# Epsilon sums of a linear-attention kernel, made once for all batches instead of once per batch

## The chip, the cores and the metric

One core of one Trainium2 chip runs the whole program. The metric is device time in microseconds (us). The kernel before took 1305.76 us, the median of 3 runs (1304.03 to 1305.9).

## What is computed

A Performer attention layer and a sparse group attention layer, each with its residual and a layer norm, on x of 16 batches x 1024 rows x 256 columns, 16 heads of 16. The part that matters here is the random-feature attention:

```
dd = (x Wk + bk) D^-1/4 proj^T           # 64 features per head
kf = exp(dd - diag - max over ALL of dd) + 1e-4
qf = exp(dd_q - diag_q - rowmax) + 1e-4
out = qf (kf^T v) / (qf (sum of kf over rows))
```

The 1e-4 in kf and qf does not go through the exponentials. For kf it becomes a term that sums v over the rows of a batch. For qf it becomes a term that sums the context (kf^T v, and the row of sums beside it) over its 64 features: the same four columns for every row of a batch. These are the epsilon sums of the title, four columns of 128 per batch, called ssum: two for the numerator, two for the denominator.

## The kernel before, in words

The rows are cut into 32 chunks of 512, two to a batch. Two phases go over all chunks, with an order of instructions on each engine that is written out by hand; each engine waits for the others through counting semaphores.

**First phase** (keys; step1 on TensorE, VectorE and ScalarE, chunk c with the back half of chunk c - 1). TensorE: the two key projections (kproj), a 1-row matmul that turns the chunk's minimum around (cmin_row, L947), the first of four value projections (vproj 0), the spread of that minimum to all partitions and a transpose (scales, L953 and L954), the other three value projections, feature units 0 and 1 (L925), the squared norms (L985), the context sums (L998), feature units 2 and 3. VectorE, in its order: the remainder of the key projection's first half (low 0, L654; a value less its rounding to fp32r), the minimum over the row that cmin_row made (crow, L668), the remainder of the second half (low 1), the copy of the spread minimum (ncs, L674), the exponents of the values' weights (warg, L675), four products (L685), the maxima of units 0 and 1 (L660), a copy (dS, L693), the copy of the context (ctxs, L696), the maxima of units 2 and 3. ScalarE: the rounded keys (L455), the weights' exponential (L461), the squares (L467), the split of the next x, the exponentials of the units (L476). cxe counts finished copies of the context; TensorE's scales of the next chunk and its first work between the phases wait for it.

**Between the phases**: the output bias (L1048), the sums of v (L1056, svs), the scale of each chunk against the global maximum (fscale, L631 on ScalarE), the first query projection.

**Second phase** (queries; step2, 32 steps and a few to run out). Each step works on chunk c and, behind it, on the last parts of chunk c - 1, its norm, and pieces of the second layer for a whole batch. In every even step the context of one batch is prepared: ScalarE scales its two halves (kcopy), GpSimd adds them and the term of svs (context), TensorE transposes the result into bank MB (k1, L1218), VectorE masks it into ctxS and denS (k1, four instructions of L740). Then TensorE multiplies ctxS and denS by a column of 1e-4 (k2, L1226) behind the first half of the pair products (pairs 0), and VectorE copies the four columns to ssum (k2, L747). Behind k2 in TensorE's order stand a spread of the second layer's output (f6, L1255), the second half of the output projection (y 1, L1142), the second half of the pair products (pairs 1, L1110 and L1114) and numerator and denominator (numden, L1128). VectorE then adds the residual (bz 1, L841), takes the norms' statistics (L848 and L829), and begins the next step with the maximum of its first unit (rowmax, L753). numden of an even step waits for k2d, the count of copies to ssum, as does the transpose of the pooled rows (pl2).

At the start SP issues the loads that the first chunk waits for, and GpSimd's queue those of weights that are needed later.

Of the kernel before, what the change touches and what calls it, by code (L numbers as in the profile page):

```python
# [28 lines left out]
ALU = mybir.AluOpType  # L29
ACT = mybir.ActivationFunctionType  # L30
AX = mybir.AxisListType.X

P = 128
B, S, E = 16, 1024, 256
H, D, M = 16, 16, 64
EH = E // P
CH = 512
T = CH // P
NC = B * S // CH
CPB = S // CH  # L40
# [4 lines left out]
EPS = 1e-4  # L45
# [8 lines left out]
def performer_kernel(nc, x, xt, wq, wk, wv, wvs, wo, proj, cols, rows, fq, fk, fv, fo, consts, out):  # L54
    ctx = ExitStack()
    with ctx:
        def sb(name, shape, dt=F32):
            return ctx.enter_context(nc.sbuf_tensor(name, shape, dt))

        def sem(name):  # L60
            return ctx.enter_context(nc.semaphore(name))

        bank = ctx.enter_context(nc.psum_tensor("bank", [P, 8, 512], F32))
# [23 lines left out]
        expand = sb("expand", [P, S // P, P], F32R)  # L87
        ones1 = sb("ones1", [1, P])
        epscol = sb("epscol", [P, 1])
# [14 lines left out]
        ctxs = sb("ctxs", [P, NC, E])  # L104
# [13 lines left out]
        fscale = sb("fscale", [P, NC])  # L118
        xsb = sb("xsb", [P, EH, B])
        svs = sb("svs", [P, B, 4])  # L120
# [5 lines left out]
        ctxS = sb("ctxS", [P, EH, P])  # L126
        denS = sb("denS", [P, EH, P])
        ssum = sb("ssum", [P, 4])
        e2 = [sb(f"e2_{i}", [P, 4, CH]) for i in range(EH)]
        oT = sb("oT", [P, EH, CH])  # L130

        ef_rows = [e[:].rearrange("p t (a e) -> p (t a) e", e=E) for e in ef]
        X1 = [ef_rows[0][:, 0:8, :], ef_rows[0][:, 8:16, :]]
# [31 lines left out]
            xHd xLd kp kHd sqd kLd dTr dTd dd negd ed cmd crr crd cbd wargd wd vr vd cxr cxe xsd  # L165
            nst fsc sc1 sc2 xsbd svr svd comb
            aqp aqH aqsq aqL add amx abr abH abL bwr axr
            kcp kcs kcd k1r k1d k2r k2d
            bdd be bnr bln brc brt bru bna bot byr bz bst bve bve0 brs brs0 bx1 plr pld p2r p2d
            f1r f1q f1d f2r f2m f2s f2e f2t f2n f2a f3r f3d f4r f4d f5r f5d f5l f6r f6z f6st f6ve f6ve0 f6rs f6rs0 f6o gsum""".split()  # L170
        s = {n: sem(n) for n in names}
# [65 lines left out]
        KB, VB, FB, SB, XB = 0, 2, 4, 6, 7  # L237
        UNIT_PAIR = [FB, KB, VB, FB]
        CB = 384
        QB, NB, DN, TB, MB = 0, 4, 5, 6, 7  # L240
# [81 lines left out]
        def _(pl):  # L322
            pl.dma_start(colsb[:], cols).then_inc(s["c_load2"], 16)
            pl.dma_start(sel_in, consts[8]).then_inc(s["c_load2"], 16)
            pl.dma_start(wos[:], wo).then_inc(s["c_load3"], 16)
            pl.dma_start(bvrep[:], rows[0]).then_inc(s["c_load3"], 16)
            pl.dma_start(bo2[:], rows[1]).then_inc(s["c_load3"], 16)
# [311 lines left out]
        def _(dve):  # L639
# [12 lines left out]
            def low(c, g):  # L652
                dve.wait_ge(s["kHd"], 2 * c + g + 1)
                dve.scalar_tensor_tensor(kL[:, g, :], bank[:, KB + g, :], colsb[:, 2 + g:3 + g],  # L654
                                         kH[:, g, :].bitcast(F32), ALU.add, ALU.subtract).then_inc(s["kLd"], 1)
# [5 lines left out]
                                  ALU.max, negate=True).then_inc(s["negd"], 1)  # L661

            def step1(c, par, front=True, back=True):
                if front:
                    low(c, 0)
                if back:
                    dve.wait_ge(s["crr"], c)
                    dve.tensor_reduce(crow[:], bank[96:97, SB, P:2 * P], AX, ALU.min).then_inc(s["crd"], 1)  # L668
                if front:
                    low(c, 1)  # L670
                if back:

                    dve.wait_ge(s["cbd"], c)
                    dve.tensor_copy(ncs[:, bass.ds(c - 1, 1)], bank[:, XB, CB:CB + 1])  # L674
                    dve.scalar_tensor_tensor(  # L675
                        warg[:].rearrange("p (t h) -> p t h", h=H),
                        bank[:, XB, 256:384].rearrange("p (t h) -> p t h", h=32)[:, :, 0:H],
                        bank[:, XB, CB:CB + 1],
                        negc[1 - par][:].unsqueeze(2).to_broadcast([P, T, H]),
                        ALU.subtract, ALU.add).then_inc(s["wargd"], 1)  # L680
                    for t in range(T):
                        if t == 0:
                            dve.wait_ge(s["wd"], c)
                        dve.wait_ge(s["vr"], 2 * (c - 1) + t // 2 + 1)
                        dve.tensor_tensor(  # L685
                            vw[:, t, :, 0:D],
                            bank[:, VB + t // 2, (t % 2) * E:(t % 2 + 1) * E].rearrange("p (h d) -> p h d", d=D),
                            vw[:, t, :, D:2 * D], ALU.mult).then_inc(s["vd"], 1)
                if front:
                    maximum(c, par, 0)  # L690
                    maximum(c, par, 1)
                    dve.wait_ge(s["dTr"], c + 1)
                    dve.tensor_copy(dS[:], bank[:, SB, 0:P]).then_inc(s["dTd"], 1)  # L693
                if back:
                    dve.wait_ge(s["cxr"], c)
                    dve.tensor_copy(ctxs[:, c - 1, :], bank[:, XB, 0:E]).then_inc(s["cxe"], 1)  # L696
                if front:
                    maximum(c, par, 2)
                    maximum(c, par, 3)
                    dve.wait_ge(s["negd"], T * c + T)  # L700
                    dve.tensor_reduce(cmin[:], negc[par][:], AX, ALU.min).then_inc(s["cmd"], 1)
# [18 lines left out]
            def query(n, par, o):  # L720
# [9 lines left out]
            dve.tensor_scalar(svs[:].rearrange("p b g -> p g b"),  # L730
                              bank[:, MB, 0:4 * B].rearrange("p (g b) -> p g b", b=B),
                              colsb[:, 6:7], EPS, ALU.add, ALU.mult).then_inc(s["svd"], 1)

            def k1(b):

# [6 lines left out]
                                          ALU.mult).then_inc(s["k1d"], 1)  # L742

            def k2(b):
                dve.wait_ge(s["k2r"], b + 1)
                need(dve, "bna", 4 * b)
                dve.tensor_copy(ssum[:], bank[:, MB, 0:4]).then_inc(s["k2d"], 1)  # L747

            def rowmax(c, t):

# [103 lines left out]
            def step2(i, r):  # L854
# [32 lines left out]
                if k.ctx is not None:  # L887
                    k2(k.ctx)
# [22 lines left out]
        def _(pe):  # L911
# [130 lines left out]
                query(0, 0, 0, 0)  # L1042
                query(0, 0, 0, 1)

            pe.wait_ge(s["c_load3"], 16 * 8)
            pe.wait_ge(s["cxe"], NC)
            for g in range(EH):
                last = pe.matmul(bank[:, FB, 0:E], bvrep[:, g, :], wos[:, g, :], start=g == 0, stop=g == EH - 1)  # L1048
# [5 lines left out]
            for q in range(4):  # L1054
                for g in range(EH):
                    last = pe.matmul(bank[:, MB, q * B:(q + 1) * B], wvsum[:, g, q * P:(q + 1) * P], xsb[:, g, :],  # L1056
                                     start=g == 0, stop=g == EH - 1)
# [160 lines left out]
                    last = pe.transpose(bank[:, MB, g * P:(g + 1) * P], ctxb[:, g * P:(g + 1) * P], ident[:])  # L1218
                last.then_inc(s["k1r"], 1)

            def k2(b):

                pe.wait_ge(s["k1d"], 4 * (b + 1))
                for n, m in enumerate((ctxS, denS)):
                    for g in range(EH):
                        last = pe.matmul(bank[:, MB, 2 * n + g:2 * n + g + 1], m[:, g, :], epscol[:],  # L1226
                                         start=True, stop=True)
                last.then_inc(s["k2r"], 1)

            def f5(b):  # L1230

# [27 lines left out]
            def step2(i, r):  # L1259
                k = Step(i, r)  # L1260
                c, par = k.c, k.par
                ci = 2 * i + r // 2
                if k.a:
                    query_unit(c, par, 0)
                    query_unit(c, par, 1)
                    query_unit(c, par, 2)
                if k.b:
                    numden(c - 1, 1)
                if k.a:
                    query_unit(c, par, 3)  # L1270
                if k.p:
                    pl1(c - 2, k.x1, par, k)
                if k.f3 is not None:
                    f3(k.f3)
                if k.a:
                    bias(c, k)
                if k.p:
                    pl2(c - 2, k)
                if k.q:
                    query(k.n, k.npar, k.ni, 0)  # L1280
                if k.f3 is not None:
                    f4(k.f3, c - 2 if k.p else None)
                if k.q:
                    query(k.n, k.npar, k.ni, 1)
                if k.f3 is not None:
                    f5(k.f3)
                if k.f1 is not None:
                    f1(k.f1)
                if k.b:
                    y(c - 1, 0, k.a)  # L1290
                if k.f3 is not None:
                    f6(k.f3, 0, k)
                if k.ctx is not None:
                    k1(k.ctx, k.f3)
                if k.f6 is not None:
                    f6(k.f6, 2, k)
                if k.a:
                    pairs(c, par, ci, 0, k.q)
                if k.ctx is not None:
                    k2(k.ctx)  # L1300
                if k.f3 is not None:
                    f6(k.f3, 1, k)
                if k.f6 is not None:
                    f6(k.f6, 3, k)
                if k.b:
                    y(c - 1, 1, k.a)
                if k.f1 is not None:
                    f2(k.f1)
                if k.a:
                    pairs(c, par, ci, 1, k.q)  # L1310
                    if k.f3 is not None:
                        pe.wait_ge(s["f6z"], 4 * k.f3 + 1)
                    if k.f6 is not None:
                        pe.wait_ge(s["f6z"], 4 * k.f6 + 3)
                    numden(c, 0, k.ctx, k.b)
# [76 lines left out]
```

## Time and profile before

| | |
|---|---|
| median of 3 runs | 1305.76 us |
| profiled execution, its own time | 1304.94 us |
| its span (first to last instruction) | 1303.1 us |
| TensorE busy, share of the span | 88% |
| VectorE, ScalarE, GpSimd | 67%, 59%, 32% |
| first phase, about | 17 to 455 us |
| second phase, about | 463 to 1303 us |
| granted TensorE clock, mean | 0.965 |

The span lies inside the time of the profiled execution; the difference, 1.84 us, is start and end around it. Engines: PE is TensorE's matmuls, PEld its weight loads, DVE VectorE, ACT ScalarE, POOL GpSimd, SP the engine that issues most transfers. In a row of the timeline the bracket at the end tells how long the engine stood idle before the instruction and what ended that. The chain of waits is followed back from the last instruction of the program: a piece on it is time that the program waited for.

### The profile page before, as it was taken

To read this page: it belongs to the slowest core of one execution; us is meant where nothing else is said; L and a number is where in the kernel's file an instruction comes from. 1 tells how busy PE (TensorE), PEld (TensorE's weight loads), DVE (VectorE), ACT (ScalarE), POOL (GpSimd) and SP (SyncE) were. 2 spreads that over 40 slices of the span, in tenths; PEclk is the share of its full clock that TensorE was granted. 3 is DMA by queue.
4 is the path that set the end of the run, shared out by engine and by line. 5 is a ranking of instruction groups with operands and counts; after the bars stand their busy time and mean duration, and the time that the engine had idled before them with its cause. 6 is when DMAs were issued, how large, how long until landed. Compare 5 with 4: busy or idle time off the path is not lost.

```text
span 1303.1 us, 35222 instructions
## 1 busy us (share of the span) xinstructions
PE 1140.4 (88%) x14100; PEld 826.6 (63%) x14100; DVE 875.1 (67%) x1800; ACT 764.8 (59%) x1240; POOL 418.0 (32%) x451
## 2 busy tenths in 40 slices
PE   2999999999999878989899989989899989989862
PEld 2888888888888755656556656656556655656541
DVE  2666767676666536577777777777777776777733
ACT  3666766666666435565655656665655665665520
POOL 3121211212121013234344344344344344344324
PEclk9999999999999889999999999999999999999965
DMA  6424242433333322213222322322222322321001
GB/s 210 147 99 145 97 141 100 133 108 129 112 125 117 114 88 70 96 56 97 102 88 86 111 87 90 106 87 94 101 87 93 102 87 85 110 87 60 7 33 65
DMA packets 59053, 128.58 MB, mean 99 GB/s; under 512 B 4080, under 2 KB 45552, under 8 KB 50816
## 3 DMA queue, kind: packets, MB, share of 16 engines
q1 hardware_dynamic: 58304, 125.79, 28.8%
q0 software_dynamic: 704, 2.17, 0.4%
q8 instruction: 31, 0.51, 0.2%
q14 instruction: 14, 0.11, 0.0%
HBM read 73.42 MB, written 54.53 MB: 98 GB/s over the span
## 4 chain that ended last, share of the span: by engine, by line
PE 52%; DVE 26%; issue 11%; POOL 5%; ACT 4%; DMA 2%; SPq 1%; ACTq 0%; DVEq 0%; POOLq 0%
PE bank L925 9%; PE bank L1142 8%; DVE stab L753 6%; PE bank L1128 6%; PE bank L998 5%; PE bank L914 4%; PE bank L916 3%; PE bank L915 3%; DVE negc L660 3%; DVE bst L848 3%; PE bank L1177 2%; DVE bst L829 2%; PE bank L1110 2%; DVE vw L790 2%; POOL ef L387 2%
## 5 line engine op out<-in xcount | busy, mean ns | idle before, releaser
L925 PE MATMUL bank<-pbH,kq 64*128 64x256 f32 x2048 | 228.2, 297 | 39.5 <-DVE stab L753 33.8
L925 PEld LDWEIGHTS bank<-pbH,kq 64*128 64x128 f32 x2048 | 171.8, 186 | 110.8 <-DVE stab L753 68.1
L551 ACT ACTIVATE e<-bank 128x1024 f32<-128x1024 f32 x128 | 124.1, 1021 | 145.1 <-PE bank L1114 145.1
L476 ACT ACTIVATE ef<-bank,negc 128x1024 f32<-128x1024 f32 x128 | 142.8, 1116 | 75.2 <-DVE negc L660 74.2
L753 DVE TENSOR_REDUCE stab<-bank 128x16 f32<-128x1024 f32 x128 | 153.1, 1215 | 29.5 <-PE bank L925 29.5
L660 DVE TENSOR_REDUCE negc<-bank 128x1 f32<-128x1024 f32 x128 | 150.7, 1219 | 15.3 <-PE bank L925 14.9
L925 PE MATMUL bank<-pbN,kq 64*128 64x256 f32 x1024 | 145.0, 279 | 0.0
L1142 PE MATMUL bank<-wos,oT 128*128 128x256 f32 x512 | 126.1, 390 | 2.3 <-POOL oT L368 2.3
L368 POOL TENSOR_TENSOR oT<-vw 128x512 f32<-128x512 f32 x64 | 82.1, 1282 | 106.1 <-DVE vw L790 55.3
L337 POOL COPY xsum<-xsp 128x2 f32 (+1 forms) x32 | 5.9, 184 | 339.1 <-ACT xHL L448 339.1
L1142 PEld LDWEIGHTS bank<-wos,oT 128*128 128x128 f32 x512 | 95.6, 194 | 21.4 <-POOL oT L368 6.4
L722 DVE SCALAR_TENSOR_TENSOR kq<-bank,colsb,kq 128x512 fp32r<-128x512 f32 x64 | 48.1, 751 | 86.9 <-ACT kq L504 86.9
L925 PEld LDWEIGHTS bank<-pbN,kq 64*128 64x128 f32 x1024 | 98.0, 187 | 0.0
L354 POOL TENSOR_TENSOR rstd<-rstd,mhalf 128x4 f32<-128x4 f32 x32 | 32.4, 1013 | 184.2 <-DVE rstd L814 184.2
L1128 PE MATMUL bank<-e,denS 128*32 128x512 f32 x512 | 72.5, 639 | 19.5 <-DVE vw L790 19.5
L580 ACT ACTIVATE ef<-ef,nmr,rstd 128x256 f32<-128x256 f32 x128 | 69.3, 589 | 33.2 <-POOL ef L387 22.3
L654 DVE SCALAR_TENSOR_TENSOR kq<-bank,colsb,kq 128x512 fp32r<-128x512 f32 x64 | 48.1, 751 | 53.8 <-ACT kq L455 52.8
L914 PE MATMUL bank<-wvH,xHL 128*128 128x256 f32 x256 | 79.2, 309 | 0.0
L504 ACT ACTIVATE kq<-bank,colsb 128x512 fp32r<-128x512 f32 x64 | 44.0, 688 | 55.0 <-PE bank L916 55.0
L348 POOL TENSOR_TENSOR xr<-xs,bo 128x1024 f32<-128x1024 f32 x32 | 76.2, 2382 | 0.0
L338 POOL TENSOR_TENSOR xHL<-xs,xHL 128x1024 fp32r<-128x1024 f32 x32 | 76.1, 2378 | 0.1
L914 PE MATMUL bank<-xHL,wkH 128*128 128x512 f32 x128 | 54.3, 424 | 22.0 <-POOL xHL L338 21.8
(161 smaller groups left out, 2669.8 us busy)
## 6 DMA issues: line engine op xcount, KB each, us to landing
xsplit<-xHL SPq DMA_DIRECT2D x32, 1024.0 KB, 4.8
xHL<-xsplit SPq DMA_DIRECT2D x32, 1024.0 KB, 4.9
xs<-in_xt SPq DMA_DIRECT2D x32, 512.0 KB, 5.6
xs<-in_x SPq DMA_DIRECT2D x32, 512.0 KB, 6.0
out<-ef SPq DMA_DIRECT2D x16, 1024.0 KB, 9.1
bias_rows<-bhl SPq DMA_DIRECT2D x32, 128.0 KB, 1.7
bst<-bias_rows SPq DMA_DIRECT2D x128, 16.0 KB
wvsum<-in_wvs POOLq DMA_DIRECT2D x1, 512.0 KB, 6.9
```

The costliest lines, as they stand in the source:

```text
L338: pl.tensor_tensor(xL[par].rearrange("p a n -> p (a n)"), xs[par][:].rearrange("p t e -> p (t e)"), xH[par].rearrange("p a n -> p (a n)"). ...
L348: pl.tensor_tensor(xr[par][:], xs[par][:], bo2[:].unsqueeze(1).to_broadcast([P, T, E]), ALU.add).then_inc(s["axr"], 1)
L368: pl.tensor_tensor(oT[:, g, :], nrec[g], rden[g], ALU.mult).then_inc(s["bot"], 1)
L476: act.activation(ef[par][:, t, :].rearrange("p (g e f) -> p e g f", g=EH, e=2), bank[:, b:b + 2, :].rearrange("p e (g f) -> p e g f", g=EH ...
L551: act.activation(e2[g][:, 2 * jj:2 * jj + 2, :], bank[:, 2 * jj:2 * jj + 2, :], ACT.Exp).then_inc(s["be"], 1)
L580: act.activation(dst[:, half * T + t, :], z[:, t, :], ACT.Identity, bias=nmr[:, t:t + 1], scale=rstd[:, t:t + 1]).then_inc(s["bx1"], 1)
L660: dve.tensor_reduce(negc[par][:, t:t + 1], bank[:, b:b + 2, :].rearrange("p e f -> p (e f)"), AX, ALU.max, negate=True).then_inc(s["negd"], 1)
L753: dve.tensor_reduce(stab[:, t].rearrange("p (g w e h) -> p w e g h", w=2, e=2, h=4)[:, 0], bank[:, b:b + 2, :].rearrange("p e (g h m) -> p ...
L914: pe.matmul(dst, wH, vH, start=start, stop=False)
L925: last = pe.matmul(bank[:, b + e, cols_], k_[h_, g, rows_], p_[h_, :], start=n == 0, stop=n == 2)
L1128: last = pe.matmul(bank[32 * j:32 * j + 32, bk, :], m[:, g, 32 * j:32 * j + 32], e2[g][:, j, :], start=True, stop=True)
L1142: last = pe.matmul(bank[:, Y_BANK[n], (t % 2) * E:(t % 2 + 1) * E], oT[:, g, t * P:(t + 1) * P], wos[:, g, :], start=g == 0, stop=g == EH - 1)
```

## The change

The row sums of the context (over the 64 features) are taken in the first phase, chunk by chunk, by one more instruction of VectorE behind the context's copy, from the same bank; cxe now counts that one. Between the phases VectorE scales these sums by fscale, adds the two chunks of a batch and the term of svs (times 64): three small instructions. In step 0 of the second phase four matmuls with a constant 0/1 matrix (perm, 128 x 4 x 128) put the sums of all 16 batches into the order that is needed, in 64 columns of bank MB, and one instruction of VectorE multiplies them by 1e-4 into ssall. In each even step TensorE's k2 is gone, and VectorE copies the batch's four columns from ssall to ssum, without a wait for TensorE. The constant is loaded at the start, on GpSimd's queue, into a buffer that is free until then. In the first phase, crow stands ahead of low 0 in VectorE's order, where it stood between low 0 and low 1.

```diff
+        perm = e2[1][:, 0, :].rearrange("p (a n) -> p a n", a=4)
...
             pl.dma_start(sel_in, consts[8]).then_inc(s["c_load2"], 16)
+            pl.dma_start(perm[:], consts[9]).then_inc(s["c_load3"], 16)
...
             def step1(c, par, front=True, back=True):
-                if front:
-                    low(c, 0)
                 if back:
                     dve.wait_ge(s["crr"], c)
                     dve.tensor_reduce(crow[:], bank[96:97, SB, P:2 * P], AX, ALU.min).then_inc(s["crd"], 1)
                 if front:
+                    low(c, 0)
                     low(c, 1)
...
                     dve.wait_ge(s["cxr"], c)
-                    dve.tensor_copy(ctxs[:, c - 1, :], bank[:, XB, 0:E]).then_inc(s["cxe"], 1)
+                    dve.tensor_copy(ctxs[:, c - 1, :], bank[:, XB, 0:E])
+                    dve.tensor_reduce(csum[:, c - 1, :], bank[:, XB, 0:E].rearrange("p (q m) -> p q m", m=M), AX,
+                                      ALU.add).then_inc(s["cxe"], 1)
...
+            dve.wait_ge(s["fsc"], 1)
+            dve.wait_ge(s["cxe"], NC)
+            dve.tensor_tensor(csum[:], csum[:], fscale[:].unsqueeze(2).to_broadcast([P, NC, 4]),
+                              ALU.mult).then_inc(s["css"], 1)
+            dve.wait_ge(s["css"], 1)
+            cs2 = csum[:].rearrange("p (b k) q -> p b k q", k=CPB)
+            dve.tensor_tensor(bsum[:], cs2[:, :, 0, :], cs2[:, :, 1, :], ALU.add).then_inc(s["cst"], 1)
+            dve.wait_ge(s["cst"], 1)
+            dve.wait_ge(s["svd"], 1)
+            dve.scalar_tensor_tensor(bsum[:], svs[:], float(M), bsum[:], ALU.mult, ALU.add).then_inc(s["csd"], 1)
...
             def k2(b):
-                dve.wait_ge(s["k2r"], b + 1)
+                if isinstance(b, int) and b == 0:
+                    dve.wait_ge(s["csr"], 1)
+                    dve.tensor_scalar(ssall[:].rearrange("p b n g -> p n b g"),
+                                      bank[:, MB, E:E + 4 * B].rearrange("p (n b g) -> p n b g", n=2, g=EH), EPS, None,
+                                      ALU.mult).then_inc(s["csa"], 1)
+                    dve.wait_ge(s["csa"], 1)
                 need(dve, "bna", 4 * b)
-                dve.tensor_copy(ssum[:], bank[:, MB, 0:4]).then_inc(s["k2d"], 1)
+                dve.tensor_copy(ssum[:], ssall[:, bass.ds(b, 1), :, :].rearrange(
+                    "p a n g -> p (a n g)")).then_inc(s["k2d"], 1)
...
-            pe.wait_ge(s["c_load3"], 16 * 8)
+            pe.wait_ge(s["c_load3"], 16 * 9)
...
-            def k2(b):
-
-                pe.wait_ge(s["k1d"], 4 * (b + 1))
-                for n, m in enumerate((ctxS, denS)):
-                    for g in range(EH):
-                        last = pe.matmul(bank[:, MB, 2 * n + g:2 * n + g + 1], m[:, g, :], epscol[:],
-                                         start=True, stop=True)
-                last.then_inc(s["k2r"], 1)
+            def eps_sums():
+
+                pe.wait_ge(s["csd"], 1)
+                pe.wait_ge(s["k1d"], 4)
+                for n in range(2):
+                    for i_ in range(EH):
+                        last = pe.matmul(bank[:, MB, E + n * 2 * B:E + (n + 1) * 2 * B], perm[:, 2 * n + i_, :],
+                                         bsum[:].rearrange("p b (g i) -> p i b g", i=2)[:, i_], start=i_ == 0,
+                                         stop=i_ == 1)
+                last.then_inc(s["csr"], 1)
...
-                if k.ctx is not None:
-                    k2(k.ctx)
+                if isinstance(c, int) and c == 0:
+                    eps_sums()
```

## Rows read from the trace of the kernel before

**Rows 1.** Chain of waits, first phase, one chunk: start, us on the chain, what.

```profile
208.77 0.30 DVE crow L668
...
211.97 1.66 PE bank L925 x24
...
216.06 0.93 PE bank L925 x10
```

**Rows 2.** Timeline of that chunk: start us, us, engine, line, instruction.

```profile
203.07 0.42 DVE L696 COPY ctxs<-bank 128x256 f32 x1 [0.76 <-PE bank L998]
203.87 2.36 DVE L660 TENSOR_REDUCE negc<-bank 128x1 f32<-128x1024 f32 x2 [0.37 <-PE bank L925]
...
207.41 0.38 PE L947 MATMUL bank<-ident,cmin 128*1 128x128 f32 x2
...
207.99 0.75 DVE L654 SCALAR_TENSOR_TENSOR kq<-bank,colsb,kq 128x512 fp32r<-128x512 f32 x1 [1.57 <-ACT kq L455]
...
209.09 0.75 DVE L654 SCALAR_TENSOR_TENSOR kq<-bank,colsb,kq 128x512 fp32r<-128x512 f32 x1
...
209.21 0.35 PE L953 MATMUL bank<-crow,ones 1*128 1x1 f32 x2 [0.51 <-DVE crow L668]
...
209.49 0.33 PE L954 MATMUL bank<-ident,dS 128*128 128x128 f32 x1
...
209.94 0.16 DVE L674 COPY ncs<-bank 128x1 f32 x1
...
211.35 1.25 ACT L467 ACTIVATE sq<-bank,colsb 128x512 f32<-128x512 f32 x2
```

**Rows 3.** Waits over the whole span: who, for whom, us in total, times, longest.

```profile
PE bank L953 <- DVE crow L668: 15.1, 30, 0.5
```

**Rows 4.** Durations of VectorE's reductions by line, ns min/median/max.

```profile
L660 DVE TENSOR_REDUCE negc<-bank x128: 1214/1215/1227, 28.9 to 443.6; 128x1 f32<-128x1024 f32 x128
...
L770 DVE TENSOR_REDUCE mx<-bank x16: 682/682/685, 551.9 to 1273.6; 128x8 f32<-128x512 f32 x16
```

**Rows 5.** Chain of waits, second phase, k2 of two even steps.

```profile
766.62 0.99 PE bank L1226 x8
...
863.38 1.05 PE bank L1226 x8
```

**Rows 6.** Timeline of the first of these steps.

```profile
766.74 1.94 ACT L551 ACTIVATE e<-bank 128x1024 f32<-128x1024 f32 x2 [2.47 <-PE bank L1114]
...
767.48 0.49 PE L1255 MATMUL bank<-og,expand 128*128 128x256 f32 x2
...
769.73 0.69 DVE L841 TENSOR_TENSOR ef<-xr,bank 128x512 f32<-128x512 f32 x1 [1.03 <-PE bank L1142]
```

**Rows 7.** Waits over the whole span, TensorE's k2 for VectorE's masks.

```profile
PEld bank L1226 <- DVE denS L740: 6.4, 14, 0.5
```

**Rows 8.** Waits of the first 22 us, ScalarE.

```profile
ACT expand L440 <- DMA ef<-in_const_expand: 10.3, 1, 10.3
```

**Rows 9.** Window in that stretch: busy time of the engines; PEclk, DMA share, GB/s.

```profile
12.00:14.00 2.00, 0.00 (x0) 0.00 (x0) 0.00 (x0) 0.00 (x0) 0.00 (x0) 1.00 1.04 367
```

**Rows 10.** Timeline between the phases.

```profile
455.48 1.10 PE L1048 MATMUL bank<-wos,bvrep 128*128 128x256 f32 x4 [0.62 <-DVE ctxs L696]
...
455.94 0.20 DVE L718 TENSOR_TENSOR xsb<-xsum 128x32 f32<-128x32 f32 x1
...
463.22 0.31 ACT L631 ACTIVATE fscale<-ncs,nstab 128x32 f32<-128x32 f32 x1
...
464.47 4.66 DVE L753 TENSOR_REDUCE stab<-bank 128x16 f32<-128x1024 f32 x4 [1.30 <-PE bank L925]
```

**Rows 11.** Chain of waits: numerator and denominator of two even steps.

```profile
653.11 3.62 PE bank L1128 x16
...
776.72 1.92 PE bank L1128 x16
```

**Rows 12.** Window inside the first of them; the granted clock is third from the end.

```profile
654.00:655.00 1.00, 1.00 (x12) 0.37 (x8) 0.97 (x4) 1.00 (x3) 0.00 (x0) 0.50 0.00 0
```

More of the change, by code:

```diff
@@ L128, in performer_kernel @@
         ssum = sb("ssum", [P, 4])
+        csum = sb("csum", [P, NC, 4])
+        bsum = sb("bsum", [P, B, 4])
+        ssall = sb("ssall", [P, B, 2, EH])
         e2 = [sb(f"e2_{i}", [P, 4, CH]) for i in range(EH)]
         oT = sb("oT", [P, EH, CH])
+        perm = e2[1][:, 0, :].rearrange("p (a n) -> p a n", a=4)
         ef_rows = [e[:].rearrange("p t (a e) -> p (t a) e", e=E) for e in ef]
@@ L167, in performer_kernel @@
             aqp aqH aqsq aqL add amx abr abH abL bwr axr
-            kcp kcs kcd k1r k1d k2r k2d
+            kcp kcs kcd k1r k1d k2d css cst csd csr csa
             bdd be bnr bln brc brt bru bna bot byr bz bst bve bve0 brs brs0 bx1 plr pld p2r p2d
@@ L1368 @@
         nhones[r, g, 16 * g + r // D] = -0.125
+    perm = np.zeros((P, 4, P), f32)
+    for n in range(2):
+        for i in range(2):
+            for d in range(D):
+                for q in range(4):
+                    perm[32 * q + D * n + d, 2 * n + i, 32 * q + D * i + d] = 1
     pool = np.zeros((P, 32), f32)
@@ L1379 @@
     made = dict(ident=ident, negident=-ident, hones=hones, nhones=nhones, pool=pool, pmask=pmask, hmask=hmask,
-                expand=expand, sel=sel)
+                expand=expand, sel=sel, perm=perm)
     for n, v in made.items():
```

## The prediction

> **What bounds the kernel now.** I read the page first, for the two phases; then the chain of waits in each of them, to see which line stands on it; then the timeline of one period, to see what every instruction of that period waits for; then the table of waits, for how often a pattern repeats.
>
> In the first phase the chain goes once round for each chunk: the maxima of units 2 and 3, the exponential of unit 3, the rounded keys on ScalarE, low 0 and crow on VectorE, scales on TensorE, and from there TensorE without a gap through units 0 and 1 up to the next unit 2 [rows 1]. What to see there: crow is on it although it is a short instruction, because it stands behind low 0, which waits for ScalarE. Its own input, the row of cmin_row, is there from 207.79 (207.41 + 0.38); it starts at 208.77 [rows 1, 2]. TensorE waits 0.51 us for it in this chunk and 15.1 us in 30 chunks [rows 2, 3]. A second path runs beside that one: low 0, crow, low 1, ncs, the weights' exponential, the squares. The squares end at 212.60 (211.35 + 1.25) and unit 1 starts at 212.80, half way through the 24 matmuls that begin at 211.97 [rows 1, 2]. So that path has at most 0.20 us of slack against TensorE's, and both have to get shorter.
>
> In the second phase the chain takes in k2's matmuls of 15 of the 16 even steps, all but step 0: 0.99 us in 6 steps, 1.05 us in 9, of which one of each kind is shown [rows 5]. In the 9 the masks of k1 come on the chain ahead of them.
>
> **The sum is made against** the profiled execution: 1304.94 us, its span 1303.1 and 1.84 us around it. That is 0.8 us under the median of 1305.76; savings worked out there are taken off the median.
>
> **crow ahead of low 0.** crow can start at 207.82 (207.79, and 0.03 us as between neighbours here) and end at 208.12. low 0 starts at 208.15 where it started at 207.99, because VectorE works in order: the move costs low 0 0.16 us. Then low 1 follows low 0 directly. Before, crow stood between them and each of the three began 0.03 us after the end of the one ahead (207.99 + 0.75 = 208.74, crow 208.77; its end 209.07, low 1 209.09) [rows 1, 2]. Two neighbours elsewhere overlap instead: two maxima of 1.215 us take 2.36 us together, 0.07 us less than their sum [rows 2, 4]. So low 1 starts at 208.15 + 0.68 = 208.83, and ncs can start at 209.51, 0.43 us earlier than its 209.94 [rows 2]. Its other input, the transpose, ends at 209.82 (209.49 + 0.33) and comes 0.51 us earlier with TensorE, at 209.31, in time. All on the second path moves by 0.43, TensorE's path by up to 0.51. The bounds per chunk are these: without the overlap low 1 starts at 208.93 and ncs at 209.71, a gain of 0.23; with the slack of the squares in full the gain is TensorE's 0.51. I take 0.43, as the rows for neighbours without crow between them are the nearest. Over 30 chunks: 12.9 us, ends 6.9 and 15.3.
>
> The Trainium skill (VectorE: DVE Perf Modes, The DRAIN you can't avoid) says that the next instruction does not start before the pipe of the one ahead is empty; by that low 1 would have no overlap, and this term would be the lower end. The same page (Two Vector instructions with no wait between them) lets an instruction start earlier unless it is held, among other reasons because it reads PSUM from another group of 32 partitions than the last reader of PSUM; crow reads partition 96, the others partition 0. The rows show both spacings, so I go by them.
>
> **csum.** One more reduction, 128x256 to 128x4, from PSUM, per chunk. Reductions of 1024 and 512 columns take 1.215 and 0.682 us [rows 4], that is 1.04 ns a column, so 256 columns take 0.42 us. It stands between the context's copy (ends 203.49) and the maximum of unit 2, which starts at 203.87 after 0.37 us of waiting for TensorE [rows 2]. With the overlap of 0.07 on both sides VectorE is free at 203.77: hidden, with 0.10 us to spare. These times move together, since copy and unit 2 both follow the context sums. Cost 0; if the cover were gone, 0.42 us a chunk, 12.6 us in 30. Behind csum waits cxe; the scales of the next chunk come 6 us later, so nothing there. After the last chunk it is exposed: TensorE's first work between the phases waits for the copy [rows 10], so 0.35 us (0.42 less the overlap); bounds 0 and 0.42. I count 0.4.
>
> **k2 out of the second phase.** TensorE goes from the pair products straight to the spread (L1255 at 767.48), y 1, pairs 1 and numden. The chain loses 0.99 us in 6 steps and 1.05 in 9: 5.9 + 9.5 = 15.4 us [rows 5]. What is late next? bz 1 at 769.73 had waited 1.03 us for y 1 [rows 6], so it starts earlier by all of it; VectorE loses its wait for k2 as well. Pairs 1 needs the exponentials that end at 768.68 (766.74 + 1.94) [rows 6]; the end of y 1 moves from 769.7 to 768.7, the same moment, so ScalarE takes over only by hundredths. From bz 1 the chain stays on VectorE into the next step, so the gain is carried on. Bounds: TensorE also stood idle ahead of k2 for the masks, 6.4 us in 14 steps [rows 7], which could come on top, 21.8; half, if another engine takes over, 7.7. The ssum copy stays, now without TensorE ahead of it; it is done long before numden.
>
> **One-time work.** The constant is 256 KB more in the stretch in which ScalarE waits 10.3 us for a load on SP's queue [rows 8]. The transfers are saturated there, share 1.04 at 367 GB/s [rows 9]; 0.262 MB at that rate is 0.7 us, if all of it comes ahead of that load. It stands in GpSimd's queue ahead of the weights, not in SP's; one issue more there delays only loads needed hundreds of us later. Cost 0.7, bounds 0 and 1.4. The three small instructions on VectorE begin when fscale is there, at 463.53; at 0.20 to 0.30 us each they end by 464.4, and rowmax starts at 464.47 on TensorE's word [rows 10]: 0, at most 0.5 without the cover. Queued behind that wait is rowmax alone. Step 0's four matmuls are as many as k2's there, which were off the chain, and its two more instructions on VectorE come ahead of an idle stretch: 0, at most 1.
>
> **The sum:** -12.9 - 15.4 + 0.4 + 0.7 = -27.2 us: 1277.7 for the profiled execution, 1278.5 for the median.
>
> **Rivals.** (1) *No overlap of low 0 and low 1.* For it: every neighbour of crow shows a gap. Against: the pair of maxima. First phase -6.9: 1284.5. The Trainium skill (VectorE: DVE Perf Modes, The DRAIN you can't avoid) would have this one. (2) *The first phase gains nothing*, because csum is exposed (a start 0.1 us later than reckoned eats its cover) or the minimum's row comes too late. Against: the waits of 0.37 and of 15.1 us are there in every chunk [rows 2, 3]. 12.6 us less: 1291. (3) *Half of k2's time comes back* as waits of TensorE for the exponentials. For: they end within 0.05 us of where y 1 will. Against: bz 1 and VectorE do not wait for them. 7.7 us less: 1286. (4) *Slower, by the clock.* In one of the steps numerator and denominator took 3.62 us instead of 1.92 [rows 11], at a granted clock of 0.50, the lower of the two levels, 1.2 GHz [rows 12]; TensorE had run at full clock and had just waited for VectorE. It fell so 4 times in the second phase. Taking matmuls out could let it fall more often: each fall costs 1.70 us, so from 16 more falls on (27.2 / 1.70) the change is no gain, and with one in each of the 28 other steps it is 20 us slower, 1326. Against: the gap of k2 closes and the work around it moves together, so TensorE's busy share does not drop.
>
> The Trainium skill (TensorE: Matmul & The Clock Gate, Part 1) says that the slow clock is the default and activity releases it, which is the reason to hold (4) possible; the rows show the falls but not what brings them.
>
> **How the numbers follow.** The forecast gets 0.58, its own range 1273 (upper end of the first phase, some of the idle time ahead of k2) to 1283; (1) 0.14, (2) 0.12, (3) 0.12, (4) 0.04. From 1272 to 1289 all but (2), (4) and some tail are in, about 0.8. A measurement of this kernel can tell about 0.2%, 2.6 us, from no change. All cases but (4) are far below that: faster 0.94, same 0.02 (a middling form of (4)), slower 0.04.
>
> **What would show it.** First phase: 12.7 us from unit 2 to unit 2 where it is 13.15; no wait of L953 for crow; low 1 0.68 us behind low 0; the maximum of unit 2 still waiting a little for TensorE behind csum. Second phase: L1255 directly behind the pair products; bz 1 1 us closer to them. At the start ScalarE's wait 0.7 us longer. Wrong would be: a wait of TensorE or VectorE of the removed length at a new place, csum ending after unit 2, or more falls of the clock.

## The result and the profile after

The changed kernel took 1310.57 us (median of 8 runs, 1309.15 to 1322.29), the kernel before 1305.47 us beside it (8 runs, 1302.59 to 1306.86): ratio 1.0064, interval 1.0034 to 1.0095. Slower by 0.6%, where 1278.5 us had been forecast. The profiled execution took 1322.29 us, its span is 1320.5 us, the mean granted clock 0.940. It is the longest of the eight, 11.7 us above their median, so the losses read from it below may be larger than those of a middling run.

**What came as forecast.** The timeline of VectorE in one chunk of the first phase, with the first matmuls of unit 2 on TensorE, to be held against [rows 2] (start, us, engine, line, instruction, count, idle time before it and what ended it):

```profile
203.62 0.29 DVE L671 TENSOR_REDUCE crow<-bank 1x1 f32<-1x128 f32 x1 [1.42 <-PE bank L969]
203.95 1.41 DVE L659 SCALAR_TENSOR_TENSOR kq<-bank,colsb,kq 128x512 fp32r<-128x512 f32 x2
205.27 0.15 DVE L678 COPY ncs<-bank 128x1 f32 x1
...
211.32 0.39 PE L947 MATMUL bank<-pbH,kq 64*128 64x256 f32 x2
...
211.55 0.42 DVE L700 COPY ctxs<-bank 128x256 f32 x1 [0.84 <-PE bank L1020]
211.89 0.41 DVE L701 TENSOR_REDUCE csum<-bank 128x256 f32 x1
212.34 2.35 DVE L665 TENSOR_REDUCE negc<-bank 128x1 f32<-128x1024 f32 x2
```

crow now waits for its own row on TensorE and no longer for ScalarE. The two remainders take 1.41 us together, 0.75 + 0.75 less an overlap of 0.09. csum ends at 212.30 (211.89 + 0.41) and the maxima of units 2 and 3 start at 212.34. That is 1.02 us behind the first matmul of unit 2, where it was 1.03 before (203.87 in [rows 2], less 202.84 here):

```profile
202.84 0.39 PE L925 MATMUL bank<-pbH,kq 64*128 64x256 f32 x2
```

So in this chunk csum does not delay the maxima, though it fills almost all of VectorE's wait for TensorE. From the first copy of the context to the last, 31 intervals, the first phase takes 395.8 us (46.0 to 441.8); before it was 411.4 (43.5 to 454.9).

In the second phase k2 is gone from the step, to be held against [rows 6]. The timeline of TensorE and VectorE in one even step after:

```profile
705.59 0.41 PE L1136 MATMUL bank<-bst,selq 4*128 4x512 f32 x4
705.93 0.51 PE L1279 MATMUL bank<-og,expand 128*128 128x256 f32 x2
706.27 1.89 PE L1164 MATMUL bank<-wos,oT 128*128 128x256 f32 x8
...
706.30 0.16 DVE L768 COPY ssum<-ssall 128x4 f32 x1
```

The spread of f6 (L1279) follows the pair products directly.

**What came beside it.** The same timeline, TensorE alone, from the end of that step on:

```profile
710.39 1.04 PE L1150 MATMUL bank<-e,ctxS 128*32 128x512 f32 x8
715.14 0.58 PE L947 MATMUL bank<-pbH,kq 64*128 64x256 f32 x2 [3.71 <-issue]
715.52 0.42 PE L947 MATMUL bank<-pbN,kq 64*128 64x256 f32 x2
715.73 0.42 PE L947 MATMUL bank<-pbH,kq 64*128 64x256 f32 x2
718.16 0.58 PE L947 MATMUL bank<-pbH,kq 64*128 64x256 f32 x2 [2.02 <-issue]
...
720.04 1.04 PE L947 MATMUL bank<-pbH,kq 64*128 64x256 f32 x4
...
722.07 1.93 PE L1150 MATMUL bank<-e,denS 128*32 128x512 f32 x8
```

TensorE stops twice, for 3.71 and 2.02 us, and the releaser is "issue": no semaphore, no other engine. The place is the back edge of the loop in which TensorE runs its second phase. The loop's body holds four steps and is run through six times, so there are five back edges. Behind the stop eight matmuls of L1150 take 1.93 us; ahead of it eight of the same line take 1.04. The table of waits (us in total, times, longest), from 490 to 1240 us:

```profile
PEld bank L947 <- issue: 40.3, 18, 4.6
...
PE bank L947 <- issue: 26.7, 10, 3.7
```

Ten stops, two for each back edge, 26.7 us. The chain of waits goes through them; start, us, what:

```profile
710.53 1.03 ACT e L556
711.56 3.58 issue
715.14 1.01 PE bank L947 x6
716.15 2.02 issue
718.16 2.29 PE bank L947 x18
```

What moved in that time is in the DMA queues between 720 and 1120 us (packets, MB, share of 16 engines):

```profile
q1 hardware_dynamic: 22319, 35.34, 26.9%
q8 instruction: 33, 0.54, 0.5%
```

q8 carries instructions: 33 packets of 16 KB in 400 us. Its row in the whole page was 31 packets before and is 76 after. The trace of before has no packet of that queue from 720 to 1120 us: its loop was fetched in the first pass, which ends at about 721 us, and then stayed.

From the first maximum of a unit in the second phase (rowmax) to the last, the changed kernel takes 778.2 us (454.7 to 1232.9); before it was 753.7 (464.5 to 1218.2).

### The profile page after: what moved, and what is told of

It is laid out like the page before. It is cut to its first block, busy times and chain, and to the rows that moved or that the text cites. A ratio compares the mean times of both kernels' runs of the same rounds, so it can differ in the third digit from the quotient of the medians.

```text
span 1320.5 us, 35061 instructions
## 1 busy us (share of the span) xinstructions
PE 1154.3 (87%) x13980; PEld 828.7 (63%) x13980; DVE 879.1 (67%) x1836; ACT 764.8 (58%) x1240; POOL 418.3 (32%) x452
## 4 chain that ended last, share of the span: by engine, by line
PE 67%; DVE 19%; issue 6%; POOL 4%; ACT 3%; DMA 1%; SPq 1%; DVEq 0%; ACTq 0%; POOLq 0%
PE bank L947 12%; PE bank L936 8%; PE bank L1164 7%; PE bank L937 6%; PE bank L938 6%; PE bank L1150 6%; DVE stab L775 6%; PE bank L1020 5%; PE bank L1132 3%; DVE bst L870 2%; PE bank L1199 2%; DVE bst L851 2%; DVE vw L812 2%; PE bank L1279 2%; DVE vw L806 2%
## 5 line engine op out<-in xcount | busy, mean ns | idle before, releaser
L947 PE MATMUL bank<-pbH,kq 64*128 64x256 f32 x2048 | 241.5, 308 | 61.6 <-DVE stab L775 28.9
L947 PEld LDWEIGHTS bank<-pbH,kq 64*128 64x128 f32 x2048 | 180.0, 195 | 139.4 <-DVE stab L775 64.8
L947 PE MATMUL bank<-pbN,kq 64*128 64x256 f32 x1024 | 149.2, 287 | 0.0
L728 DVE SCALAR_TENSOR_TENSOR kq<-bank,colsb,kq 128x512 fp32r<-128x512 f32 x64 | 48.1, 751 | 91.5 <-ACT kq L509 91.5
L947 PEld LDWEIGHTS bank<-pbN,kq 64*128 64x128 f32 x1024 | 102.6, 196 | 0.0
L1150 PE MATMUL bank<-e,denS 128*32 128x512 f32 x512 | 77.6, 681 | 16.8 <-DVE vw L812 16.8
L359 POOL TENSOR_TENSOR rstd<-rstd,mhalf 128x4 f32<-128x4 f32 x32 | 32.4, 1014 | 171.3 <-DVE rstd L836 171.3
L1150 PE MATMUL bank<-e,ctxS 128*32 128x512 f32 x512 | 74.6, 657 | 0.0
```

Source lines behind the costliest of these rows:

```text
L947: last = pe.matmul(bank[:, b + e, cols_], k_[h_, g, rows_], p_[h_, :], start=n == 0, stop=n == 2)
L1150: last = pe.matmul(bank[32 * j:32 * j + 32, bk, :], m[:, g, 32 * j:32 * j + 32], e2[g][:, j, :], start=True, stop=True)
```

## The experiments

**Two theories.** *Place*: instructions reach TensorE in blocks of 256, a packet of 16 KB each. The body of the loop has 1712 instructions now, 1746 before, and by where it begins it lies in 7 blocks or in 8; with 8 it is fetched again in each pass. The loop began at instruction 5627 of TensorE's program, 251 past a multiple of 256, and lay in 7 blocks; it begins at 5580 now, 204 past one. An unknown number of instructions ahead of the program, taken to be the runtime's, shifts both alike. The two counts of a pass, 1712 and 1746, are those of TensorE's records between two back edges. The begins are counted in the program, and no trace shows them; an error that both share would go into the shift. *Rivals*: the loss is in the change's own operations (crow's move, the sums, step 0), or the padding of the test helps by its delay.

The Trainium skill (Runtime: NRT & Kernel Launch, Instruction fetch mechanics) says that TensorE holds 2048 instructions, refilled in blocks of 16 KB or 256 instructions, and that a taken branch to code outside the current window of two blocks stalls until it is fetched. The rows agree in the size of a packet and in the stall behind the branch, 2.5 to 3.7 us at the five back edges here. They differ in the window: the loop of before is some 7 blocks long, and no packet came for its back edges between 720 and 1120 us. An estimate from the 2048 instructions that the Trainium skill (the same section) gives, eight blocks, would let a loop in 8 stay as well; the 76 packets say that it did not.

**Moving the loop.** The edit does nothing but take up room: two waits on a semaphore that has long been reached make one instruction.

```diff
             pe.wait_ge(s["bo_done"], 1)
+            for _ in range(94):
+                pe.wait_ge(s["sc1"], 2)
             run_steps(pe, step2)
```

With 94 waits, that is 47 instructions, the changed kernel's loop begins where that of before began. With 60 instructions the loop of *before* leaves its place.

> The changed kernel with 47 more instructions on TensorE (waits for a count long reached) ahead of its second loop, so that the loop begins at the same place of TensorE's instruction stream as in the kernel before; no order, no work is altered. Theory 'place' (the loop's instructions now lie over one 16 KB block too many and are fetched again in each pass): the 5 stalls at the loop's back edge (2.5 to 3.7 us and again 2.0 to 2.6 us each) are gone, instruction packets fall from 76 to about 31, and the time is what the prediction's sum gave, 1278 to 1282 us. Rival 'order' (TensorE stalls there because k2 no longer stands in its queue): stalls stay, 1309 us or up to 2 us more for the added waits. Rival 'clock' (the falls of the clock are the cause, not a consequence): stalls or not, the granted clock stays at 0.94 to 0.95 and the time above 1300 us.

Measured: 1274.09 us (1268.97 to 1276.2), ratio to before 0.9761 (0.9732 to 0.9791).

> The kernel before with 60 more such waits ahead of the same loop, nothing else: the loop is moved to a place where it lies over 8 blocks of 256 instructions instead of 7 if the boundaries are where theory 'place' needs them. Theory 'place': stalls of about 5 us at each back edge as in the changed kernel, about 76 instruction packets, 25 to 45 us slower than the kernel before, 1330 to 1350 us. Rivals 'order' and 'clock': 1305 to 1308 us, as no work is altered.

Measured: 1318.62 us (1308.79 to 1325.82), ratio 1.0099 (1.0054 to 1.0143). The same kind of padding speeds one kernel up and slows the other down, so it is not the delay. The loss, 14.1 us, was smaller than the 25 to 45 expected.

At the back edge that answers to the one above, the timeline of the changed kernel with 47 instructions:

```profile
703.67 1.04 PE L1150 MATMUL bank<-e,ctxS 128*32 128x512 f32 x8
704.64 0.39 PE L947 MATMUL bank<-pbH,kq 64*128 64x256 f32 x2
704.87 0.28 PE L947 MATMUL bank<-pbN,kq 64*128 64x256 f32 x2
704.99 0.40 PE L947 MATMUL bank<-pbH,kq 64*128 64x256 f32 x4
```

No gap. Its DMA queues from 720 to 1120 us have no row of q8:

```profile
q1 hardware_dynamic: 24316, 37.98, 28.5%
```

The windows of 13 us behind three back edges of the changed kernel (busy us and count of each engine; the granted clock is third from the end):

```profile
714.00:727.00 13.00, 9.60 (x72) 5.58 (x72) 5.63 (x6) 3.17 (x6) 3.58 (x2) 0.61 0.01 3
818.00:831.00 13.00, 9.20 (x92) 5.74 (x96) 6.69 (x7) 3.68 (x7) 3.60 (x2) 0.74 0.01 3
921.00:934.00 13.00, 8.88 (x96) 5.73 (x96) 6.80 (x8) 3.68 (x7) 3.61 (x2) 0.74 0.01 3
```

and behind the same three back edges with 47 instructions:

```profile
703.50:716.50 13.00, 11.09 (x123) 6.92 (x116) 10.35 (x22) 8.86 (x17) 6.15 (x5) 1.00 0.15 51
798.00:811.00 13.00, 10.90 (x122) 6.73 (x115) 10.34 (x23) 8.97 (x17) 6.14 (x5) 1.00 0.13 44
894.50:907.50 13.00, 10.90 (x122) 6.88 (x115) 10.36 (x22) 8.80 (x17) 6.15 (x5) 1.00 0.11 39
```

Behind the stops the clock stands partly at the lower level (1.2 GHz), and without the stops it stays at the upper (2.4 GHz) in these stretches. From the first rowmax to the last the two kernels differ by 40.7 us (778.2 - 737.5), 8.1 for each back edge, of which 5.3 are the stops (26.7 / 5). The falls can account for the 2.8 that remain: a mean clock of 0.74 over 13 us is 6.8 us at half the clock ((1 - 0.74) x 13 / 0.5), in which TensorE does 3.4 us less work if it is busy throughout. The windows from the first rowmax to the last, the changed kernel without and with the 47 instructions, show the same for all of it:

```profile
454.70:1232.90 778.20, 685.52 (x6218) 436.64 (x6218) 543.18 (x1178) 447.14 (x771) 303.65 (x329) 0.95 0.26 86
450.70:1188.20 737.50, 663.83 (x6218) 424.77 (x6219) 541.85 (x1178) 447.32 (x772) 304.43 (x329) 0.98 0.27 90
```

The same 6218 matmuls keep TensorE busy 21.7 us longer (685.52 - 663.83), 4.3 for each back edge, at a lower mean clock. Both figures are upper estimates. No run has the stops without the falls, so the split between the two is reckoned and not measured.

**The period of 256, and where it turns.** The same edit with other counts.

> The changed kernel with 25 instructions of nothing ahead of TensorE's second loop. Its body of 1712 instructions then begins at instruction 5605 of TensorE's program, 229 past a multiple of 256. Theory place (the body must lie within 7 blocks of 256 instructions, counted from a start that the runtime's own instructions ahead of the program shift by some 5 to 51): still 8 blocks if that shift is under 27, then 1300 to 1325 us, some 70 packets of instructions in the whole execution and stalls of 2 to 4 us at each back edge; 7 blocks if the shift is 27 or more, then 1270 to 1277 us and 31 packets. Rival (any delay or padding of TensorE ahead of the loop helps, by its shift against the other engines): about half of what 47 instructions gave, 1290 us, with no tie to the packets.

Measured: 1279.76 us (2 runs, 1277.88 to 1281.64), 31 packets and no stop: 7 blocks, so the shift is 27 or more. The time is 2.8 us above what *place* expected and 10 below what the rival did.

> The changed kernel with 100 instructions of nothing ahead of TensorE's second loop: the body begins at instruction 5680, 48 past a multiple of 256. Theory place: 7 blocks if the runtime's shift is 32 or less, then 1270 to 1280 us and about 31 packets of instructions; 8 blocks if it is over 32, then 1300 to 1325 us. With the run of 25 instructions at least one of the two must be fast, both only for a shift of 27 to 32. Rival (padding helps by its delay): 1274 us or a little less or more, whatever the shift, and the same for 175 and 303 instructions, each later by what the padding itself takes.

Measured: 1285.48 us (2 runs), 49 packets, two stops of L947 for "issue", 7.9 us. The time lies in neither range of *place*. By the packets the loop is in 8 blocks, so the shift is over 32, but not every pass fetches, and *place* had not expected that.

> The changed kernel with 175 instructions of nothing ahead of TensorE's second loop: the body begins at instruction 5755, 123 past a multiple of 256, so with any shift from 5 to 51 it ends in the eighth block. Theory place: 1300 to 1330 us, 60 to 80 packets of instructions, stalls at the back edges. Rival (padding helps by its delay): 1274 to 1285 us.

Measured: 1303.55 us (8 runs, 1299.95 to 1310.76), 76 packets, one stop at each of the five back edges. The packets and stops are as *place* expected. That the time falls into its range is luck: some 14 us of it are the padding's own price (128 instructions more than 47, at the 0.11 us each of the next run), which the expectation had not counted.

> The changed kernel with 303 instructions of nothing (47 and one whole block of 256) ahead of TensorE's second loop: the body begins at instruction 5883, 251 past a multiple of 256, as with 47. Theory place: as fast as with 47 apart from what the padding itself takes, 1274 to 1288 us, about 32 packets of instructions, and no stall at the back edges. Rival (delay): the same as with 175 instructions plus the price of 128 more, so not faster than that run.

Measured: 1303.99 us (8 runs, 1296.22 to 1307.88). In time this missed what *place* expected, and it is what the rival had asked for. The trace says why. The waits of the stretch between the phases, 430 to 490 us:

```profile
PEld bank L947 <- issue: 27.3, 1, 27.3
PE bank L947 <- issue: 26.6, 1, 26.6
```

The 303 instructions themselves stop TensorE for 26.6 us ahead of the loop; I had priced them too low. The first rowmax comes at 478.8 us where it came at 450.7 with 47: 28.1 us for 256 instructions, 0.11 us each. In the loop there is nothing of that: 739.7 us from the first rowmax to the last, and 32 packets, one more for 256 instructions more, none of them between 820 and 1120 us. So a whole block of padding changes nothing for the loop.

> The changed kernel with 245 instructions of nothing ahead of TensorE's second loop: the body begins at instruction 5825, 193 past a multiple of 256. Theory place, with the runtime's shift of 33 to 51 that the runs with 25 and 100 leave: the body lies in 8 blocks and its first block ends 12 to 30 instructions behind the back edge (it ends 1 to 19 behind it in the changed kernel, 82 to 100 behind it with 175), so each pass should stall twice, at the start and again some instructions later, about as in the changed kernel: from the first row maximum to the last 765 to 780 us, where the changed kernel's profile has 778, that with 175 instructions 754 and that with 47 737; about 76 packets of instructions; in all 1320 to 1345 us with the padding. Rival (one stall for each pass wherever the body lies, and the larger loss of the changed kernel is chance): 750 to 758 us and one stall of 3 us for each pass.

Measured: 1324.55 us (2 runs), 77 packets, 769.0 us from the first rowmax to the last, ten stops, two for each back edge. One of the pairs in its timeline:

```profile
929.32 0.39 PE L947 MATMUL bank<-pbH,kq 64*128 64x256 f32 x2 [2.88 <-issue]
929.54 0.28 PE L947 MATMUL bank<-pbN,kq 64*128 64x256 f32 x2
929.66 0.40 PE L947 MATMUL bank<-pbH,kq 64*128 64x256 f32 x4
929.89 0.29 PE L947 MATMUL bank<-pbN,kq 64*128 64x256 f32 x2
930.01 0.27 PE L947 MATMUL bank<-pbH,kq 64*128 64x256 f32 x1
932.20 0.59 PE L947 MATMUL bank<-pbH,kq 64*128 64x256 f32 x3 [1.92 <-issue]
```

Here 11 matmuls lie between the two stops, in the changed kernel 6 (2 + 2 + 2, at 715.14 to 715.73). A matmul and its weight load are two instructions: 22 against 12, so the second stop came 10 instructions later. The loop began 11 earlier in its block (193 against 204). So the second stop stands at a fixed place against the blocks, to be taken for the end of the loop's first block. With the runs of 25 and 100 this fits a shift of about 40 (204 + 40 + 12 = 256; 193 + 40 + 22 = 255), worked out from these rows; they leave out the few register and semaphore instructions at the loop's head, and the shift is smaller by as many.

All runs of the loop's place together. "Stops" are the waits of TensorE's matmuls for "issue" at the loop's first line, 490 to 1240 us; the last column is from the first rowmax to the last in the profiled execution:

| kernel, instructions added | begin past 256 | packets | stops, us | rowmax to rowmax, us |
|---|---|---|---|---|
| changed, 25 | 229 | 31 | none | 736.5 |
| changed, 47 | 251 | 31 | none | 737.5 |
| changed, 303 | 251 | 32 | none | 739.7 |
| changed, 100 | 48 | 49 | 2, 7.9 | 740.8 |
| changed, 175 | 123 | 76 | 5, 14.0 | 753.8 |
| changed, 245 | 193 | 77 | 10, 22.6 | 769.0 |
| changed, none | 204 | 76 | 10, 26.7 | 778.2 |
| before, none | 251 | 31 | none | 753.7 |
| before, 60 | 55 | 58 | 3, 11.5 | 768.0 |

Each back edge that stops for a fetch goes with 9 packets more: 45 for five (76 - 31; with 245 instructions, where the program is longer by a block as with 303, 77 - 32), 18 for two (49 - 31), 27 for three (58 - 31). That is one packet more than the loop's 8 blocks. With 100 instructions the stops of 7.9 us cost only 3.3 us against 47 (740.8 - 737.5), so a stop is not always lost in full.

**The change's own parts.** crow's move alone, in the kernel before, whose loop it leaves in place:

```diff
             def step1(c, par, front=True, back=True):
-                if front:
-                    low(c, 0)
                 if back:
                     dve.wait_ge(s["crr"], c)
                     dve.tensor_reduce(crow[:], ...)
                 if front:
+                    low(c, 0)
                     low(c, 1)
```

> The kernel before with the move in the first phase alone (the minimum ahead of low 0). TensorE's stream is word for word that of before, so no theory expects stalls in the second phase. The prediction's term: 0.43 us a chunk in 30 chunks, 12.9 us (1292.5 us); the trace of the changed kernel, 13.15 - 12.68 = 0.47 us a chunk, has 14 us. If low 0 and low 1 overlapped only in the presence of csum: 7 us.

Measured: 1288.44 us (1287.75 to 1289.44), ratio 0.9881 (0.9864 to 0.9897): 16.1 us under the 1304.49 beside it, more than the 12.9 to 14 expected. The first phase takes 395.2 us from the first copy of the context to the last, 16.2 less.

The rest of the change alone: crow where it was (the edit reversed), with the 47 instructions.

> The changed kernel with the loop at the old place (47 waits) and with the minimum back between low 0 and low 1: csum, the sums between the phases and k2's removal alone. Theory 'place': 15 us of k2's removal less 2 us at the start and between the phases, and csum hidden or nearly so (up to 3 us, as its cover was reckoned at 0.10 us): 1291 to 1296 us. Rival 'order': above 1315 us.

Measured: 1288.23 us (1284.14 to 1292.76), ratio 0.9872 (0.9834 to 0.9909): 16.3 us less, a gain 2.8 us larger than the 1291 to 1296 us expected; two of the four runs lie near 1284 and two above 1292. The first phase is as before (410.9 us); from the first rowmax to the last it takes 737.8 us where before took 753.7. The two parts add up to 32.4 us, and together (47 instructions) they gave 30.4.

csum left out:

```diff
-                    dve.tensor_copy(ctxs[:, c - 1, :], bank[:, XB, 0:E])
-                    dve.tensor_reduce(csum[:, c - 1, :], ..., ALU.add).then_inc(s["cxe"], 1)
+                    dve.tensor_copy(ctxs[:, c - 1, :], bank[:, XB, 0:E]).then_inc(s["cxe"], 1)
...
-            dve.tensor_tensor(csum[:], csum[:], fscale[:]..., ALU.mult).then_inc(s["css"], 1)
+            dve.memset(csum[:], 0.0).then_inc(s["css"], 1)
```

> The changed kernel with 47 instructions of nothing, without csum: the reduction of each chunk in the first phase and the product with fscale between the phases are left out, and zeros stand in for them. If csum is hidden as the prediction says, the first phase (from the first copy of the context to the last, 396.9 us with csum and 395.2 in the run with crow alone) is the same within 0.7 us, and the time 1272 to 1276 us. Rival (VectorE is at its limit once crow is moved, so that a part of csum shows): the first phase at 395.2 or below, and the time 1 to 3 us lower, 1271 to 1273.

Measured: 1275.2 us (4 runs, 1273.41 to 1276.27), ratio 0.9784 (0.9759 to 0.9809), first phase 395.6 us. The whole is not faster than with csum (0.9761). The first phase is 1.3 us shorter than the 396.9 of the run with 47 instructions, more than the 0.7 allowed, but the eight profiles with csum and with crow's move have 394.7 to 396.9. So nothing shows of 0.41 us in each of 32 chunks, which would be 13 us.

The new constant's load moved behind the weights on GpSimd's queue:

```diff
-            pl.dma_start(perm[:], consts[9]).then_inc(s["c_load3"], 16)
             pl.dma_start(wos[:], wo).then_inc(s["c_load3"], 16)
...
                 pl.dma_start(dst[:], w).then_inc(s["c_load3"], 16)
+            pl.dma_start(perm[:], consts[9]).then_inc(s["c_load3"], 16)
```

> The changed kernel with 47 instructions of nothing and with the load of the new constant (256 KB) as the last of GpSimd's queue where it is third. If the constant is what makes the start later (the first copy of the context at 43.9 to 46.0 us in seven runs with it, 43.5 to 44.6 in three without), the first copy comes at 43.5 to 44.0 and the time is 0.5 to 1.6 us lower than 1274.1: 1272.5 to 1273.6. Rival (the start differs from run to run by chance, or the total of the loads decides): 43.9 to 46 as before and 1274 us.

Measured: 1276.83 us (6 runs, 1268.81 to 1280.86), ratio 0.9788 (0.9759 to 0.9817), the first copy of the context at 44.8 us. No gain; the start differs by as much from one execution to the next.

The fastest version is the changed kernel with 47 instructions: 2.4% under before.

## Why the prediction was wrong

**The step that failed** is the sum, "-12.9 - 15.4 + 0.4 + 0.7 = -27.2 us". It prices each instruction that is moved, added or removed, and it puts at nothing, without a reason, where the program that is left lies. In *k2 out of the second phase* the step "TensorE goes from the pair products straight to the spread" holds, but the removal of instructions from TensorE's loop was taken for a sum of durations. What the runs showed in its place: the loop's begin went from 251 to 204 past a multiple of 256, and its 1712 instructions from 7 blocks to 8, though they are fewer than the 1746 of before. The price is 36.5 us between the medians of the changed kernel without and with the 47 instructions (1310.57 - 1274.09). No rival asked where the loop lies; two of the signs named for being wrong, a wait of TensorE at a new place and more falls of the clock, did come. With the loop in its old place the change gives 1274.09, inside the range of 1273 to 1283 and 4.4 us under the forecast, of which 3.3 are crow's (16.2 - 12.9).

**crow ahead of low 0**: mechanism right, size low. 0.43 us a chunk were taken, 0.52 came (16.2 / 31), as much as the end reckoned with the slack of the squares in full, 0.51. The overlap of low 0 and low 1 is there, so rival (1) is out; rival (2) as well.

**csum at 0**: right. In the chunk shown the maxima of unit 2 start as far behind their matmuls as before, 1.02 us against 1.03, and leaving csum out gained nothing that could be measured.

**k2 at -15.4**: right, once the loop is in its old place. From the first rowmax to the last 15.9 us are gone in the kernel without crow's move (753.7 - 737.8) and 13.3 between crow alone, 750.8, and all of the change with 47 instructions (750.8 - 737.5). Rival (3), half of it back, is out.

**The load at the start at +0.7**: not settled. ScalarE's wait for the load on SP's queue is 11.1 us where it was 10.3, but it is 10.9 in the kernel before with 60 instructions, which has no constant to load. The first copy of the context came at 43.5 to 44.6 us in the three profiles without the constant's load and at 43.9 to 46.0 in the nine with it ahead of the weights, and moving the load back did nothing.

**Rival (4), falls of the clock**, had the right sign for the wrong reason. The falls came, but behind the stops, and by the reckoning above they are the smaller part of the loss; with the loop in 7 blocks the stretches behind the back edges show a clock of 1.00. The argument against it ("TensorE's busy share does not drop") is the one that the stops broke.

**Open**: why a loop in 8 blocks does not stay, and why it is fetched only in some passes when it ends early in its eighth block (with 100 instructions at the second and fourth of the five back edges, before with 60 at the second, fourth and fifth) and in each pass when it ends later. That is also why before lost less with 60 than I expected: three stops in place of five or more.

## What to carry to other kernels

An edit that adds or removes instructions ahead of or in a long loop of TensorE, the one engine that these runs show, also moves the loop against the blocks in which instructions are fetched. Before such an edit is judged, look at the instruction queue in the profile and for stops with "issue" behind the loop's back edge; if they are there, move the loop with a few instructions of nothing and measure again. A loop that is not fetched again in one place and is in another, as this one of some 1700 instructions, should have its place set on purpose, or the next edit, however good, can cost more than it saves.

## What the runs showed of the hardware

A loop of 1712 instructions on TensorE ran without a packet of instructions from its second pass on when it lay in 7 blocks of 256 (31 packets in the execution), and was fetched again in some or all passes in 8 (49 and 76): 9 packets for each pass fetched, stops of 2 to 4 us at the back edge, and a second one when the first block ends only 12 or 22 matmuls and weight loads behind it. With some 90 instructions to the end of the first block (256 - 123 - 40, with 175 added) there was one stop. An instruction of two satisfied waits took TensorE 0.11 us (28.1 us for 256).
